# Graph attention block on 8 cores: factors of the first-layer scores signalled piece by piece, GpSimd's work on w_out cut in four, first projections in pieces, new orders

## What was changed

`factors` is cut in five steps that each signal, and `scores(g, h)` waits only for L and R[0..h]. GpSimd's `wout_lo` becomes four parts of half the size, and each of them, as well as `xt_lo(2)`, waits until the first graph's five factors are written. The first graph's projections are issued in pieces (`project_a`: the two products with the weights' high part; `project_b`: the one with their low part), the first of them ahead of the last `a_rows`, and `keep_warm` is gone. The bias products and the transposes of the feed-forward part are split off (`g_open`, `r_open`) and issued earlier. `w12_lo` is in two parts, `bias_rows` in three. x_t of graph 1 is loaded ahead of adj. The bank table and the orders of TensorE, ScalarE, VectorE and GpSimd are all new.

```diff
             load_x_t(0)
             for k in range(4):
                 load_w_heads(k)
+            load_x_t(1)
             sp.dma_start(raw_adj, ...).then_inc(adj_loaded, 16)
-            load_x_t(1)
...
             def xt_lo(g):
                 pool.wait_ge(xt_hi_done, g + 1)
+                if g == 2:
+                    pool.wait_ge(lr_done, H + 1)
...
             def wout_lo(j):
-                pool.wait_ge(wo_hi_done, j + 1)
-                k = slice(j * KC // 2, (j + 1) * KC // 2)
+                pool.wait_ge(wo_hi_done, j // 2 + 1)
+                pool.wait_ge(lr_done, H + 1)
+                k = slice(j * KC // 4, (j + 1) * KC // 4)
...
-            wheads_lo(1), wheads_lo(2), wheads_lo(3), u_lo(), xt_lo(1), wout_lo(0), xt_lo(2), norm(0, 0), norm(0, 1)
-            norm(0, 2), wout_lo(1), norm(0, 3), norm(1, 0), xt_lo(3), h_lo(0, 0), norm(1, 1), h_lo(0, 1), h_lo(0, 2)
+            wheads_lo(1), wheads_lo(2), wheads_lo(3), xt_lo(1), u_lo(), xt_lo(2), wout_lo(0), bias_rows(0), norm(0, 0)
+            norm(0, 1), xt_lo(3), norm(0, 2), norm(0, 3), norm(1, 0), bias_rows(1), norm(1, 1), wout_lo(1), h_lo(0, 0)
+            wout_lo(2), norm(1, 2), wout_lo(3), h_lo(0, 1), w12_lo(0), norm(1, 3), h_lo(0, 2), h_lo(0, 3), norm(2, 0)
...
-            def keep_warm():
-                for _ in range(KEEP_WARM):
-                    nc.tensor.matmul(bank[BANK["wh", 0, 0]][:, 0:N], ones_r[:, 0:P], ones_r[:, :], start=True, stop=True)
+            def first_product(q, c, a, b, start=False, stop=False):
+                half, mc = q // NC, q % NC
+                cols = slice(half * HALF * O, (half + 1) * HALF * O)
+                return nc.tensor.matmul(bank[BANK["wh", 0, q]][:, :], xt[a][:, 0, c, mc * P:(mc + 1) * P],
+                                        wh[b][:, c, cols], start=start, stop=stop)
+            def project_a(q, c):
+                if c == 0:
+                    take("wh", 0, q)
+                pe.wait_ge(*xt_split(0))
+                pe.wait_ge(wh_hi_done, FC * (q // NC) + c + 1)
+                first_product(q, c, 0, 0, start=c == 0)
+                first_product(q, c, 1, 0)
+            def project_b(q, c):
+                half = q // NC
+                pe.wait_ge(wh_lo_dve, 1)
+                if half or c:
+                    pe.wait_ge(wh_lo_pool, FC * half + c)
+                return first_product(q, c, 0, 1, stop=c == FC - 1)
...
             def scores(g, h):
                 ps = take("z", g, h)
-                pe.wait_ge(lr_done, g + 1)
+                pe.wait_ge(lr_done, (H + 1) * g + h + 2)
...
-            def ffn_out(g, c):
+            def r_open(g, c):
                 ps = take("r", g, c)
-                pe.wait_ge(g_lo_done, g + 1)
-                rows = slice(c * P, (c + 1) * P)
+                pe.wait_ge(o_elu_done, g + 1)
                 for oc in range(OC):
                     nc.tensor.matmul(ps[:, oc * P:(oc + 1) * P], ..., is_transpose=True)
                 nc.tensor.matmul(ps[:, 0:O], ones_r[:, 0:P], b12r[:, O:2 * O], start=False, stop=False)
+            def ffn_out(g, c):
+                pe.wait_ge(g_lo_done, g + 1)
...
-            a_rows(0), a_rows(1), a_rows(2), a_rows(3), keep_warm(), project(0, 0), project(0, 1), project(0, 2)
-            f_rows(0), project(0, 3), f_rows(1), project(1, 0), scores(0, 0), scores(0, 1), scores(0, 2)
-            project(1, 1), scores(0, 3), project(1, 2), f_rows(2), project(1, 3), project(2, 0), scores(1, 0)
+            a_rows(0), a_rows(1), project_a(0, 0), project_a(1, 0), project_b(0, 0), project_a(0, 1), project_a(1, 1)
+            a_rows(2), a_rows(3), project(0, 0), project_b(1, 0), project(0, 1), project_a(2, 0), project_b(2, 0)
+            project_a(3, 0), project_a(2, 1), project_b(3, 0), project(0, 2), project_a(3, 1), project(0, 3)
+            f_rows(0), project(1, 0), f_rows(1), scores(0, 0), scores(0, 1), scores(0, 2), scores(0, 3), project(1, 1)
+            project(1, 2), f_rows(2), project(1, 3), scores(1, 0), project(2, 0), scores(1, 1), transpose(0, 0)
...
-            def factors(g):
-                dve.wait_ge(f_sp_done, g + 1)
-                if g:
-                    dve.wait_ge(z_ready, item(g - 1, H - 1))
-                nc.vector.tensor_scalar(L[:, :], f_sp[:, :], ...)
-                for h in range(H):
+            def factors(g, k):
+                if k == 0:
+                    dve.wait_ge(f_sp_done, g + 1)
+                    if g:
+                        dve.wait_ge(z_ready, item(g - 1, H - 1))
+                    ins = nc.vector.tensor_scalar(L[:, :], f_sp[:, :], ...)
+                else:
+                    h = k - 1
                     ins = nc.vector.tensor_scalar(R[:, h, :], f_sp[:, :], ...)
                 ins.then_inc(lr_done, 1)
...
-            project_lo(0, 0), masks(), f_split(0), project_lo(0, 1), factors(0), project_lo(0, 2), project_lo(0, 3)
+            project_lo(0, 0), project_lo(0, 1), masks(), project_lo(0, 2), f_split(0), factors(0, 0), factors(0, 1)
+            factors(0, 2), factors(0, 3), factors(0, 4), project_lo(0, 3), logits(0, 0), logits(0, 1), logits(0, 2)
```

More of the change, by code:

```diff
@@ L18 @@
 EPS = 1e-5
-WARM_UP, KEEP_WARM, WARM_UP_BANK = 18, 6, 7
+WARM_UP, WARM_UP_BANK = 18, 7
 BANK = {
[16 rows of a table removed]
[16 rows of a table added]
 }
@@ L320, in wout_lo, with w12_lo, bias_rows @@
             def wout_lo(j):
-                pool.wait_ge(wo_hi_done, j + 1)
-                k = slice(j * KC // 2, (j + 1) * KC // 2)
+                pool.wait_ge(wo_hi_done, j // 2 + 1)
+                pool.wait_ge(lr_done, H + 1)
+                k = slice(j * KC // 4, (j + 1) * KC // 4)
                 nc.gpsimd.tensor_tensor(wo[1][:, k, :], raw_wo[:, k, :], wo[0][:, k, :],
                                         ALU.subtract).then_inc(wo_lo_done, 1)
-            def w12_lo():
+            def w12_lo(j):
                 pool.wait_ge(w12_hi_done, 1)
[L328 to L338, removed]
+                part = [t[:, j, :, :].rearrange("p c o -> p (c o)") for t in w12s]
+                nc.gpsimd.tensor_tensor(part[1], raw_w12[:, j * OC * O:(j + 1) * OC * O], part[0],
+                                        ALU.subtract).then_inc(w12_lo_done, 1)
+            def bias_rows(k):
+                if k == 0:
+                    pool.wait_ge(b12_loaded, 16)
+                    pool.wait_ge(rows_made, 1)
+                    pool.wait_ge(pool_chain, 7)
+                    nc.gpsimd.tensor_copy(b12_hi, raw_b12).then_inc(pool_chain, 1)
+                elif k == 1:
+                    pool.wait_ge(pool_chain, 8)
+                    nc.gpsimd.tensor_scalar(b12_hi, b12_hi, row_w[0:2, 2:3], None, ALU.mult).then_inc(pool_chain, 1)
+                else:
+                    pool.wait_ge(pool_chain, 9)
+                    nc.gpsimd.tensor_tensor(b12r[0:2, :], raw_b12, b12_hi, ALU.add).then_inc(bias_made, 1)
             def norm(g, h):
@@ L440, in project @@
                 pe.wait_ge(*xt_split(g))
-                if g == 0 and mc == 0:
-                    pe.wait_ge(wh_lo_dve, 1)
-                    pe.wait_ge(wh_lo_pool, 3 if half else 1)
                 cols = slice(half * HALF * O, (half + 1) * HALF * O)
@@ L534, in attend_out, with g_open, ffn_in @@
                 mm.then_inc(o_ready, 1)
-            def ffn_in(g):
+            def g_open(g):
                 ps = take("g", g)
                 if g == 0:
-                    pe.wait_ge(w12_lo_done, 1)
                     pe.wait_ge(bias_made, 1)
+                for dc in range(OC):
+                    nc.tensor.matmul(ps[:, dc * N:(dc + 1) * N], b12r[:, dc * P:(dc + 1) * P], ones_r[:, :],
+                                     start=(dc == 0), stop=False)
+            def ffn_in(g):
+                ps = bank[BANK["g", g]]
+                if g == 0:
+                    pe.wait_ge(w12_lo_done, 2)
                 pe.wait_ge(*o_split(g))
                 for dc in range(OC):
-                    nc.tensor.matmul(ps[:, dc * N:(dc + 1) * N], b12r[:, dc * P:(dc + 1) * P], ones_r[:, :],
-                                     start=True, stop=False)
                     mm = split_product(ps[:, dc * N:(dc + 1) * N],
                                        lambda s, i: w12s[s][:, 0, i, dc * P:(dc + 1) * P],
-                                       lambda s, i: ot[s][:, g % FFN_SLOTS, i, :], OC, start=False)
+                                       lambda s, i: ot[s][:, g % FFN_SLOTS, i, :], OC, start=False,
+                                       last_stop=dc == OC - 1)
                 mm.then_inc(g_ready, 1)
-            def ffn_out(g, c):
+            def r_open(g, c):
                 ps = take("r", g, c)
-                pe.wait_ge(g_lo_done, g + 1)
-                rows = slice(c * P, (c + 1) * P)
+                pe.wait_ge(o_elu_done, g + 1)
                 for oc in range(OC):
@@ L560, in ffn_out @@
                 nc.tensor.matmul(ps[:, 0:O], ones_r[:, 0:P], b12r[:, O:2 * O], start=False, stop=False)
```

(111 more changed lines are left out.)

69 lines of the change are left out of this document (13 added, 56 removed), and 32 rows, old and new, of the table BANK.

## The program it belongs to

```python
Wh = einsum('bnf,hfo->bhno', x, W)
f1 = einsum('bhno,ho->bhn', Wh, a[:, :O]); f2 = einsum('bhno,ho->bhn', Wh, a[:, O:])
e = f1[..., :, None] + f2[..., None, :]
e = where(e > 0, e, 0.01 * e); e = where(adj > 0, e, -1e9)
out = einsum('bhnm,bhmo->bhno', softmax(e), Wh)      # one attention layer

h   = elu(gat(x, adj, W_heads, a_heads))             # 4 heads, concatenated
o   = elu(gat(h, adj, W_out, a_out))
y   = relu(o @ w1 + b1) @ w2 + b2 + o
z   = layernorm(y) * gamma + beta
out = layernorm(x + z)
```

## The kernel as it stood

| | us |
|---|---|
| median of 3 runs (135.98 to 146.41) | 136.11 |
| profiled execution, its own time | 136.19 |
| its span on the slowest core (132.8 to 134.4 over the cores) | 134.4 |
| TensorE matmul busy in that span | 116.2 (86%) |
| VectorE / ScalarE / GpSimd busy | 107.3 / 99.9 / 81.1 |
| TensorE's longest waits: for R, for the warm-up's ones, for the first low part of the weights | 1.9 / 1.2 / 1.1 |
| TensorE's three waits for the low part of the feed-forward's hidden layer, in all | 2.7 |

### Profiler output for the unedited kernel

The page is one execution under the profiler, slowest core; times in us unless marked ns, Lnnn a source line. Parts: engine busy times, 40 slices in busy tenths (PEclk is TensorE's granted clock), DMA queues, the critical chain, the costliest instruction groups (busy, mean ns, idle before and its releaser), DMA issues.

```text
span 134.4 us, 2658 instructions; the slowest of 8 cores (132.8 to 134.4 us)
## 1 busy us (share of the span) xinstructions
PE 116.2 (86%) x840; PEld 108.7 (81%) x840; DVE 107.3 (80%) x342; ACT 99.9 (74%) x247; POOL 81.1 (60%) x105
## 2 busy tenths in 40 slices
PE   6669867999999999999999999999999978868300
PEld 6568646889999999989999999999999868868200
DVE  3988599975698957989788988664659988999960
ACT  4451956969899999999999999998668376425130
POOL 6455571448826399568898574699604804727850
PEclk9999998699999999999999999999999999999955
DMA  3999587200020000000000000000000000001215
GB/s 80 237 275 379 156 176 157 109 7 0 0 78 0 5 0 0 5 0 2 2 2 5 0 0 0 0 5 0 0 0 0 7 0 0 0 0 64 97 43 116
DMA packets 3650, 6.75 MB, mean 50 GB/s; under 512 B 418, under 2 KB 1458, under 8 KB 3508
## 3 DMA queue, kind: packets, MB, share of 16 engines
q1 hardware_dynamic: 3604, 6.56, 17.4%
q10 hardware_dynamic: 32, 0.02, 0.1%
HBM read 5.53 MB, written 1.05 MB: 49 GB/s over the span
## 4 chain that ended last, share of the span: by engine, by line
PE 68%; DVE 15%; POOL 5%; issue 4%; ACT 4%; POOLq 1%; DVEq 0%
PE bank L419 38%; PE bank L498 17%; PE bank L472 5%; DVE att L845 3%; PE bank L462 3%; POOL rs L383 2%; DVE rt_lo L1028 1%; PE bank L522 1%; DVE bank L1054 1%; ACT proj_hi L597 1%; DVE pt_hi L814 1%; DVE R L891 1%; PE bank L513 1%; POOL rs L391 1%; DVE bn L1060 1%
## 5 line engine op out<-in xcount | busy, mean ns | idle before, releaser
L359 POOL TENSOR_TENSOR ht_lo<-elu_w,ht_hi 128x512 fp32r<-128x512 f32 x15 | 19.3, 1295 | 8.0 <-ACT ht_hi L597 8.0
L345 POOL TENSOR_TENSOR att<-att,inv 128x512 f32<-128x512 f32 x16 | 16.6, 1041 | 9.3 <-DVE inv L914 9.3
L498 PE MATMUL bank<-wo_hi,ht_hi 128*128 128x256 f32 x64 | 18.9, 296 | 0.0
L419 PE MATMUL bank<-pt_hi,proj_hi 128*128 128x256 f32 x64 | 18.5, 289 | 0.0
L498 PE MATMUL bank<-wo_lo,ht_hi 128*128 128x256 f32 x64 | 18.1, 282 | 0.0
L498 PE MATMUL bank<-wo_hi,ht_lo 128*128 128x256 f32 x64 | 18.1, 282 | 0.0
L419 PE MATMUL bank<-pt_lo,proj_hi 128*128 128x256 f32 x64 | 18.0, 281 | 0.0
L419 PE MATMUL bank<-pt_hi,proj_lo 128*128 128x256 f32 x64 | 18.0, 281 | 0.0
L665 ACT ACTIVATE att<-att,negmax 128x256 f32<-128x256 f32 x32 | 15.9, 506 | 0.0
L906 DVE CUSTOM_DVE_ANT_0 att<-bank,mask 128x256 f32<-128x256 f32 x32 | 12.2, 419 | 3.4 <-ACT bank L657 1.7
L419 PE MATMUL bank<-wh_hi,xt_hi 128*128 128x512 f32 x32 | 13.5, 423 | 1.1 <-POOL wh_lo L300 1.1
(11 more groups left out here) (147 smaller groups left out, 390.6 us busy)
## 6 DMA issues: line engine op xcount, KB each, us to landing
x_buf<-in_x_t SPq DMA_DIRECT2D x4, 256.0 KB, 7.3
raw_a<-in_w_heads SPq DMA_DIRECT2D x4, 256.0 KB, 6.0
raw_b<-in_w_out SPq DMA_DIRECT2D x1, 1024.0 KB, 7.1
x_buf<-in_x_rows SPq DMA_DIRECT2D x4, 256.0 KB, 5.6
out_y<-raw_a SPq DMA_DIRECT2D x8, 128.0 KB, 2.9
raw_a<-in_w SPq DMA_DIRECT2D x1, 512.0 KB, 7.3
elu_w<-in_adj SPq DMA_DIRECT2D x1, 256.0 KB, 7.0
a_out_b<-in_a_out SPq DMA_DIRECT2D x1, 256.0 KB, 6.5
```

What stands on the lines that cost most here:

```text
L345: nc.gpsimd.tensor_tensor(att[:, s, :, :], att[:, s, :, :], inv[:, s, :].unsqueeze(2).broadcast_to([P, NC, N]), ALU.mult).then_inc(probs_d ...
L359: nc.gpsimd.tensor_tensor(flat(ht[1][:, s, :, :]), elu_w[:, (i - 1) % ELU_SLOTS, :], flat(ht[0][:, s, :, :]), ALU.subtract).then_inc(h_lo_ ...
L419: mm = nc.tensor.matmul(ps, lhs(a, i), rhs(b, i), start=(start and i == 0 and j == 0), stop=(last_stop and i == n - 1 and j == 2))
L498: mm = nc.tensor.matmul(ps[:, 0:O], ht[s][:, slot, oc, mc * P:(mc + 1) * P], wo[t][:, k, :], start=(k == 0 and j == 0), stop=(k == KC - 1 ...
```

## Timing with the edit

Slower: a run takes 2.8% more time than it did.

| | before | after |
|---|---|---|
| median, us | 136.10 (135.98 to 146.41) | 139.72 (139.49 to 139.99; a fifth execution 141.15) |
| profiled execution, its own time, us | 136.19 | 139.61 |
| spans of its eight cores, us | 132.8 to 134.4 | 127.6 to 129.2 on six cores, 137.8 on two |

The ratio is 1.028, 95% interval 1.025 to 1.031: slower. It compares executions of the kernel before in which every core kept its clock (136 us) with executions of the changed kernel in which two or four cores had a lower one; the experiments take the two apart.

The account below looks back on a forecast made before the run. TensorE, never stopping from 26 us on, was taken to bound the kernel, so delay at its start delays everything. Sum: 136.1 - 3.6 - 0.7 - 0.5 + 0.3 = 132.0; predicted 131.8 us, range 129.4 to 134.2.

Parts of the forecast that it names:

- the sum: Whole kernel: time before, less gains at start, clock and tail, plus 0.3 us for tight orders and w_out's parts; 132.0 us.
- The start: TensorE up to the first scores: they begin at about 17.2 us instead of 20.86, a gain of 3.6 us.
- 0.7 + 0.5 - 0.3: After the first scores: 0.7 us from the clock, 0.5 from the tail, 0.3 lost to ScalarE's little slack and w_out's parts.
- TensorE never stops from 26 us on, so a delay at the start is a delay of the whole: Middle of the kernel: TensorE busy 34.0 of 34 us, so what the start delays there delays the whole kernel.
- L was held up by GpSimd; moving GpSimd's work behind the factors gives 2.2 us: VectorE's factors: L took 2.54 us against 0.34 for one R, beside GpSimd's w_out work; 2.2 us taken as hold-up.
- The first f_rows (the score vectors) stays at 14.4, and the first scores come at 17.2 instead of 20.86: TensorE's start: wait for u untouched, then f_rows, one projection and f_rows again, some 2.8 us, before the scores.
- The clock: 0.7 us come back: TensorE after the idle time: 5.1 us at 0.67 of its clock; up to 1.7 us recoverable, 0.7 counted.
- the case against it: Strongest way to the other side: denser middle breaks, TensorE waits, its clock falls again; 3 us or more back, 134.5 us.
- The tail gives 0.5 us: Tail, VectorE busy 7.83 of 8 us: opening the feed-forward banks early relieves TensorE and gives 0.5 us at most.

## Afterwards

### Why the prediction was wrong

The forecast was 131.8 us, faster; measured were 139.72 us, 2.8% slower. The main cause of the measured outcome is TensorE's granted clock: two or four of the eight cores ran at about 0.81 from 12 us to the end, with spans of 137.6 to 139.4 us, while the cores beside them, with the same program, needed 127.3 to 130.0. The kernel's time is that of its slowest core.

At a given clock the change gains about what was forecast, but not where it was forecast. With no core lowered, the changed kernel took 130.86 us in the one such execution, against 136.0 before: 0.96, and inside the forecast range of 129.4 to 134.2. With lowered cores on both sides, on one chip, it took 139.7 to 140.1 us against 145.6 to 146.8: again 0.96. The clock adds about 9 us to it (139.9 - 130.9) and about 10 us to the kernel before (146.0 - 136.1), whose clock fell in only one of four executions of the first measurement. (Below, a core falls when its clock goes to about 0.81.) So the measured 2.8% is 4% gained and about 7% lost to a clock that fell in one kernel and mostly not in the other. The sign of it was there beforehand: one of the kernel before's executions had taken 146.41 us, and the sum had no term for it.

That 130.86 lies in the range is in part luck. The slowest core of the kernel before in its trace (134.4 us) and the slowest of that one execution (129.1 us) differ by 5.3 us. The kernel before starts its first scores at 20.86 us and its last product here:

```profile
125.13 0.28 PE L419 MATMUL bank<-w_lo,rt_hi 128*128 128x256 f32 x1
```

The changed kernel, core 2 of that execution, its first scores and its last product:

```profile
19.01 1.37 PE L490 MATMUL bank<-R,L 128*128 128x256 f32 x8
...
121.29 0.28 PE L429 MATMUL bank<-w_lo,rt_hi 128*128 128x256 f32 x1
```

The start gives 1.9 us of the 5.3 (forecast 3.6), TensorE's work from the scores to its last product 2.0, and what follows that product 1.5 (these two were forecast at 0.7 + 0.5 - 0.3 = 0.9 together). The start was counted too high and the rest too low, and the errors largely cancel.

Point by point:

- *TensorE never stops from 26 us on, so a delay at the start is a delay of the whole.* Held: on cores that keep their clock it is busy 33.97 of 34 and 34.55 of 35 us in the middle, and ScalarE, busy 33.6 of 34 us under the new orders, did not hold it up.
- *L was held up by GpSimd; moving GpSimd's work behind the factors gives 2.2 us.* Held: L went from 2.54 to 0.41 us, 2.1 us less. The Trainium skill, page "SBUF — State Buffer", section "SBUF: two separate sides", has VectorE, in its two-port modes or with two inputs in SBUF, and GpSimd share one pair of ports as an exclusive lock, so that the one that comes second waits for the other's whole instruction. The trace before agrees, as L ended at 19.41 and GpSimd's operation beside it at 19.27; no trace shows in which mode L ran.
- *The first f_rows (the score vectors) stays at 14.4, and the first scores come at 17.2 instead of 20.86.* Held on 14 of 24 cores in the three traces of the changed kernel (17.2 to 17.7); missed on the others, with scores at 18.5 to 19.1, since f_rows itself began at 15.6 to 16.2 there. These run their first products at half pace, one of 512 columns every 0.43 us instead of every 0.234, and the last rows of a, from which u is made, come after them. The likely reason is that the six filler matmuls on ones are gone: with the old first projections, fillers included, put back, f_rows began at 14.37 to 14.87 on all cores. The fillers were not put back alone. In the execution in which no core's clock fell their spans are 128.9 to 129.1 us, and 127.6 to 128.0 us on three of the four others.
- *The clock: 0.7 us come back.* This is the step that failed: the clock was only to come back. The stretch at 0.67 after the idle time did vanish, on every core (1.00 from 13.4 to 26 us where no pair fell). It was on three of eight cores before and worth 1.55 us there: from the first scores to the end of the last product they needed 104.5 us and the five others 103.0. But the sum, and the case against it, knew only a clock that falls after idle time. The fall that decided the result has no idle time before it: it comes at 12 us in the middle of TensorE's densest stretch so far. Its price, 9 us, was three times that of the strongest case on the other side (3 us).
- *The tail gives 0.5 us.* The waits for the low part of the hidden layer went from 2.7 to 1.0 us in all, but from the first scores to the end of the last product the cores that keep their clock gained only 0.5 us (103.0 to mostly 102.5). What follows that product took 8.6 to 9.5 us before and 7.4 to 8.2 in the changed kernel's execution without a fall (one core of the profiled one with falls needed 9.2 too), which the sum had not counted. Which of the new orders did that was not tried.
- One slip in the text: the terms add up to 131.6 us, not 132.0. It decides nothing.

What draws the fall. Shown: the changed kernel needs real data in graph 0's first products for it, or in what graph 0's attention passes on from them. With zeros there, and the same instructions at the same places, it came in none of six executions on a chip on which the changed kernel fell in 8 of 8 and all kernels with real data in 28 of 31. In the three traces with a fall it came between 11 and 13 us, ahead of graph 0's attention, which speaks for the first products themselves. Shown too: the chip, or the occasion, matters much (each of the three chips of the experiments was used on one occasion). The kernel before fell in 0 of 7, 1 of 7 and 10 of 11 executions on them.

Likely: that the changed kernel is more prone to it. On the one chip that was neither all nor nothing, it and its variant with graph 1's input as late as before fell in 8 of 9 executions and the kernel before in 1 of 7; in the first measurement, whose chips are not on record, it fell in 5 of 5 against 1 of 4. Which part of the change makes it so is open. The early start was blamed for that, and the runs do not bear it out by themselves: on the chip that nearly always falls, the changed kernel with the old start fell in 5 of 6, the old kernel with the early start in 5 of 6; neither was run where the two kernels differ. What the traces give for it, a pattern found afterwards, is that a pair of cores fell when both began their real products at 7.04 to 7.39 us at full pace (five pairs of five), and not when one or both were slow (none of eleven). Against it stands one pair of the kernel before with the early start alone, both at full pace, that did not fall, on the chip where nothing fell. The first real products came at 8.6 to 9.7 us before, when the weights had arrived, and at 7.04 to 7.08 on all full-pace cores after the change (first measurement). That the common onset is the reason stays open, as do the later orders.

What the early start is worth at a given clock: 2.1 us with lowered cores (142.1 with the old start against 139.9 on the same chip), 0.6 us without (131.5 against 130.9, the latter a single execution). The traces suggest why the two differ: the fallen cores are those that started at full pace, with first scores at 17.6 us, and in the executions without a fall the cores that started at half pace decide, with 19.0; with the old start all cores have them at 19.0 to 19.6. Added to the kernel before alone it cost 1.2 us, as graph 1's input then came too late, and with that input put back to its old place in the changed kernel it lost 2.4 us with fallen cores on both sides. The rest of the change, with the old start, gave 3% by itself (131.47 against 135.96 us).

### What to carry to other kernels

Before the profile's rows are read, list the granted clock of every core and of every execution: a kernel that is 4% faster at either clock came out 2.8% slower, because the two sides were not at the same one. On eight cores a verdict wants several chips and the share of executions that fall, and a faster schedule wants a look at whether it makes its densest real work begin on all cores at once, which goes with the falls here but is not shown to cause them. When a forecast at a given clock comes out, its terms still want to be measured one by one: here the start gave 1.9 us of 3.6, and other terms made up for it. When GpSimd and VectorE work on SBUF at the same time, look for a VectorE instruction of many times its usual length.

### What the runs showed of the hardware

- The clock has a third level beside full and half: 0.81, entered at 11 to 13 us and held to the end of TensorE's work on all ten cores that have it in three traces, but for one core that went from it to the half clock at about 16.5 us, after waits, and back to 0.81 at about 19.5 (one pair of the kernel before, at a mean of 0.85 and 142.5 us, probably entered it later; there is no trace of it).
- It falls by pairs of cores, not by dies: cores 4 and 5 alone, 6 and 7 alone, 0, 1, 6 and 7 together. The Trainium skill, page "TensorE: Matmul & The Clock Gate", section "Seeing it yourself", tells of a peak-current limiter that takes the whole die to 13/16 of the clock, 81.2%. The 0.81 agrees and the die does not: cores 4 and 5 had spans of 137.8 us while 6 and 7 of the same die, at 0.98, had 127.7 and 129.1. The same section of the Trainium skill says that operands of all zeros do not trip the limiter. The variant with zeros in the first products did not trip it in ten executions, although the products of the three other graphs were of real data.
- 0.81 of the clock costs less than the 23% that it would be in proportion: products of 512 columns started every 0.263 us instead of 0.234 (12% more), those of 256 columns took 305 ns instead of 282, and the whole kernel took 7% longer.
- Cores of one execution start their first real products at different pace, some at full and some at half clock (17.3 and 18.7 us for the first scores), and the granted clock in the record of the changed kernel's first measurement reads 1.00 for both. On one core of another execution it reads 0.60 from 7 to 11 us for the same slow pace.
